# A conditioned state-space and feed-forward block: the feed-forward's scale moved to GpSimd and ScalarE, shift and gate rows in one bank

## The chip, the cores and the metric

The kernel runs on all 8 cores of one Trainium2 chip, one program with different data on each. The metric is device microseconds of the slowest core in one execution; several executions give the median. A profiled execution gives a trace of each core, and the times below are those of the slowest one, counted from its first instruction.

## The reference

For each of 4 sequences (1024 tokens, width D = 512) with one condition vector t:

```
mod = t @ Wm + bm                     # 6 vectors: shift_a, scale_a, gate_a, shift_ff, scale_ff, gate_ff
y_mod = ln(y) * (1 + scale_a) + shift_a
y = y + gate_a * s5(y_mod)            # complex diagonal state space, 128 states, scan over the tokens
scale_c, shift_c = split(t @ Wc + bc)
y_norm = ln(y) * (1 + scale_c) + shift_c
y_mod = y_norm * (1 + scale_ff) + shift_ff
out = y + gate_ff * (gelu(y_mod @ W1 + b1) @ W2 + b2)
```

## The kernel before, in words

Each core has half of a sequence: 512 tokens in 4 tiles of 128, and two halves of 256. For the state that enters it, each core also works on the 512 tokens of the first half of its sequence ("prefix"). The eight condition vectors have names in the code: A1, S1 and GA are scale, shift and gate of the state-space part, F1 and SF scale and shift of the feed-forward, A2 and S2 scale and shift of the condition norm, GF the feed-forward's gate. A vector's weights are 512x512, one DMA of 1 MB each into mod_w.

**Condition vectors.** TensorE makes the rows with a 32-column copy of the condition (cond) as stationary operand, so that the result fills a strip of 32 partitions, all equal. For S1 and for GA (mod_rows, line 576) each of the 4 chunks of D has its strip; ScalarE copies the bank to ff_rows, TensorE turns it into columns (turn_rows, line 600), and VectorE adds the 4 strips (strip_sums, line 1086). For F1, A2, S2 and SF together (ff_modulations, line 610) each vector has its strip and the 4 chunks add up in the bank: 16 products, which the trace shows as 32 instructions, since each product of two f32 operands is two. GF is made late, by VectorE, as a weighted sum along rows with cond_row, the condition on all partitions, which is loaded by a DMA.

**Order of the work.** Every engine has its instructions written out in order, with semaphores between them; nothing is planned at run time. TensorE: transposes of the identity until data is there; the prefix tiles turned; the products with B of the prefix (pre_b_products, line 556), with S1's rows ahead of their last chunk; own tiles turned (turn_x); GA's rows; products with B of the own halves (own_b_product, line 566); C turned and scaled by the gate; the state products of the first half (c_product, line 683); ff_modulations; the normalised tiles turned (turn_y); then the feed-forward, in 30 steps: w1_high and w1_low (lines 725 to 734) of one block of 128 hidden units, then the products with W2 (lines 540 to 542) of two steps before. Weights and activations of the feed-forward are split into a high and a low part, three products for one.

The second half's states are made by VectorE between the first steps: rotate_real(1) in step 0, rotate_imag(1) in step 1, then sums, scan and products, and TensorE's state products of the second half come in step 6. VectorE's own order ahead of that: prefix table, S1's sums, four prefix sums with bank and table, two output tables out_c and out_s between them, the gate's sums, two small operations on the state (prefix_summed), rotation of the first half (rotate_real, rotate_imag, rotate_sum), two scans, states, carry (the state that enters the second half, four operations on one column each), residual, statistics, normalised tiles, the feed-forward's parameters, and its input in high and low parts. In each step VectorE makes h_lo, the low part of the hidden activations, which TensorE's step after next waits for (h_lo_done).

GpSimd makes the angles' tables early, then the low parts of W1's blocks (split_w1, line 440): block 0 after minus_im_ready, block 1 after the first half's tiles are normalised, the others after u2_lo_done. ScalarE makes the high parts (line 804), the copies out of banks, the inputs u1 and half of u_hi, and gelu.

**Transfers** are issued by SP in one order: small, prefix, cond, A1, B, x, S1, GA, C, F1, A2, S2, a first block of W1, SF, the rest of W1's group 0, then W2 and W1 by groups. W2's four groups lie in the memory of A1, S1, GA and F1, so SP waits for a vector's rows before it loads over them. A call of sem.wait_ge stands on the engine's queue: whatever is behind it waits too. In the helpers, side() counts an instruction, settle() waits for all counted ones, then() does both.

```
            pe.wait_ge(pre_u_ready, KD)
            mod_rows(S1, S1_BANKS[0], s1_rows_done)
            pre_b_products(KD - 1)
...
            mod_rows(GA, GATE_BANKS[0], gate_rows_done)
            own_b_product(0, 0)
```

Of the kernel before, what the change touches and what calls it, by code (L numbers as in the profile page):

```python
# [23 lines left out]
P = 128  # L24
# [26 lines left out]
FF_MODS = (F1, A2, S2, SF)  # L51
LN_MODS = (A1, S1)
ON_TENSOR = (*LN_MODS, GA, *FF_MODS)
MODS = 8

STRIP = 32

# [45 lines left out]
def build(nc, gate_row, x_in, prefix_in, cond_in, cond_row_in, small_in, mod_in, rows_in, b_in, c_in, w1_in, w2_in, out):  # L103
    with ExitStack() as ctx:
# [18 lines left out]
        for g in range(GROUPS):  # L123
# [32 lines left out]
        cond = sb("cond", [P, KD, STRIP])  # L156
        ff_rows = sb("ff_rows", [P, D])
# [18 lines left out]
        small_loaded, cond_loaded, cond_row_loaded, b2_loaded = (  # L176
            sem(n) for n in ("small_loaded", "cond_loaded", "cond_row_loaded", "b2_loaded"))
# [5 lines left out]
        s1_rows_done, s1_rows_copied, s1_cols_turned = (  # L183
            sem(n) for n in ("s1_rows_done", "s1_rows_copied", "s1_cols_turned"))
        gate_rows_done, gate_rows_copied, gate_cols_turned = (
            sem(n) for n in ("gate_rows_done", "gate_rows_copied", "gate_cols_turned"))
# [91 lines left out]
        A1_BANKS, S1_BANKS, GATE_BANKS = ((0, 1), (2, 3)), (6, 7), (6, 7)  # L278
# [71 lines left out]
        def _(sp):  # L350
# [21 lines left out]
            for c in FF_MODS[:-1]:  # L372
                load_mod(c)
            sp.dma_start(w1_raw[0][:, :, 0:P], w1_in[0, :, :, 0:P]).then_inc(w1_first_loaded, 16)
            load_mod(FF_MODS[-1])
            sp.dma_start(w1_raw[0][:, :, P:TOK], w1_in[0, :, :, P:TOK]).then_inc(w1_loaded[0], 16)
# [18 lines left out]
            sp.wait_ge(ff_rows_done, 1)  # L395
            load_w2(3)
# [18 lines left out]
        def _(pool):  # L415
# [26 lines left out]
            nc.gpsimd.memset(ones[:], 1.0).then_inc(ones_set, 1)  # L442
            side(nc.gpsimd.iota(grid_i[:, 0:COARSE], pattern=[[FINE, COARSE]], base=0, channel_multiplier=0))
# [27 lines left out]
            add(turns, turns, whole).then_inc(turns_ready, 1)  # L471

# [33 lines left out]

            def split_w1(f, count=1):
# [30 lines left out]
        def _(pe):  # L538
# [64 lines left out]
            def ff_modulations():  # L603

                for c in FF_MODS:
                    pe.wait_ge(mod_loaded[c], 16)
# [835 lines left out]
```

## Time and profile before

| | us |
|---|---|
| median of 3 runs | 150.02 (149.75 to 150.03) |
| the profiled execution, own time | 150.57 |
| span of its slowest core, first to last instruction | 148.8 |
| spans of all 8 cores | 147.0 to 148.8 |
| TensorE busy | 137.4 (92%) |
| VectorE, ScalarE, GpSimd busy | 94.0, 70.9, 42.8 |

The span is that of the profiled execution; its own time is 1.8 us more, and 0.55 more than the median. A row of a timeline gives start, duration, engine, line, operation, out<-in with shapes, the number of merged instructions, and in brackets the idle time ahead of it with what ended it. L974 and L986 are helpers of VectorE, L804, L807 and L810 of ScalarE, L434, L437 and L440 of GpSimd, so their rows are told apart by tile names. PE is TensorE, DVE VectorE, ACT ScalarE, POOL GpSimd, SP the queue that issues transfers.

### The profile page before, as it was taken

The numbers are of one execution on the slowest core, as the hardware profiler recorded it, in microseconds if no ns is written. First come the engines' busy times: TensorE is split into PE (matmuls) and PEld (weight loads), VectorE is DVE, ScalarE is ACT, GpSimd is POOL, SyncE is SP. The second block draws the span as 40 slices with busy tenths as digits, with TensorE's granted clock in tenths as the row PEclk, the third lists the DMA queues.
The fourth block names the chain that finished last, engine by engine and source line by source line (L and its number), as shares of the span: only waits on it lengthen the run. The fifth ranks groups of instructions, "written<-read, shape, count | busy, mean of one in ns | idle before, by whom it ended". The sixth has DMA issues, their size and how long they took to land.

```text
span 148.8 us, 2324 instructions; the slowest of 8 cores (147.0 to 148.8 us)
## 1 busy us (share of the span) xinstructions
PE 137.4 (92%) x824; PEld 111.0 (75%) x824; DVE 94.0 (63%) x265; ACT 70.9 (48%) x154; POOL 42.8 (29%) x74
## 2 busy tenths in 40 slices
PE   2997889999997999999999999999999999999980
PEld 2985424688325989883998998888899899899850
DVE  1978988969998799999799478242231111451162
ACT  3296618788315887743375595432133232232300
POOL 2370683200303496453036430000000079000021
PEclk9999999999999999999999999999999999999999
DMA  7799999999999997894500000000001700021004
GB/s 124 222 273 280 349 366 356 325 302 308 365 339 322 346 322 188 228 282 127 119 22 0 4 0 0 0 0 4 0 0 4 62 10 0 0 82 62 0 0 141
DMA packets 6539, 22.07 MB, mean 148 GB/s; under 512 B 768, under 2 KB 2560, under 8 KB 4736
## 3 DMA queue, kind: packets, MB, share of 16 engines
q1 hardware_dynamic: 6384, 21.80, 48.7%
q8 instruction: 6, 0.10, 0.3%
q10 hardware_dynamic: 144, 0.13, 0.3%
q14 instruction: 5, 0.04, 0.1%
HBM read 20.87 MB, written 1.05 MB: 147 GB/s over the span
## 4 chain that ended last, share of the span: by engine, by line
PE 59%; DVE 14%; ACT 2%; issue 1%; ACTq 0%
PE bank L725 9%; PE bank L726 9%; PE bank L734 9%; PE bank L540 8%; PE bank L541 8%; PE bank L542 8%; DVE z L974 4%; PE bank L683 4%; DVE w_lo L974 3%; PE bank L610 2%; DVE z L1222 2%; DVE x L974 2%; DVE h_lo L974 1%; DVE par L974 1%; PE bank L690 1%
## 5 line engine op out<-in xcount | busy, mean ns | idle before, releaser
L974 DVE TENSOR_TENSOR h_lo<-bank,h_hi 128x256 fp32r<-128x256 f32 (+1 forms) x29 | 12.8, 440 | 40.8 <-ACT h_hi L804 40.8
L440 POOL TENSOR_TENSOR w_lo<-w_raw,w_hi 128x512 fp32r<-128x512 f32 x16 | 21.9, 1380 | 39.5 <-ACT w_hi L804 30.4
L725 PE MATMUL bank<-u_hi,w_hi 128*128 128x256 f32 (+1 forms) x120 | 31.8, 295 | 0.8 <-ACT u_hi L810 0.7
L726 PE MATMUL bank<-u_hi,w_lo 128*128 128x256 f32 (+1 forms) x120 | 31.1, 290 | 0.0
L804 ACT ACTIVATE h_hi<-bank 128x256 fp32r<-128x256 f32 (+1 forms) x29 | 11.6, 399 | 29.3 <-PE bank L542 29.2
L725 PEld LDWEIGHTS bank<-u_hi,w_hi 128*128 128x128 f32 x120 | 22.8, 190 | 3.0 <-issue 1.3
L540 PE MATMUL bank<-w_hi,h_hi 128*128 128x512 f32 x62 | 24.5, 394 | 0.0
L541 PE MATMUL bank<-w_lo,h_hi 128*128 128x512 f32 x62 | 24.4, 394 | 0.0
L542 PE MATMUL bank<-w_hi,h_lo 128*128 128x512 f32 x62 | 24.1, 389 | 0.0
L726 PEld LDWEIGHTS bank<-u_hi,w_lo 128*128 128x128 f32 x120 | 22.9, 191 | 1.4 <-issue 0.2
L938 ACT ACTIVATE bank<-bank,small 128x256 f32<-128x256 f32 (+1 forms) x30 | 13.9, 463 | 20.8 <-PE bank L734 20.8
L804 ACT ACTIVATE w_hi<-w_raw 128x512 fp32r<-128x512 f32 x32 | 18.6, 625 | 4.5 <-DMA w_raw<-h_w 4.5
L734 PE MATMUL bank<-u_lo,w_hi 128*128 128x256 f32 (+1 forms) x120 | 20.0, 290 | 0.0
L734 PEld LDWEIGHTS bank<-u_lo,w_hi 128*128 128x128 f32 x120 | 16.9, 192 | 0.3
L974 DVE TENSOR_TENSOR w_lo<-w_raw,w_hi 128x512 fp32r<-128x512 f32 x16 | 15.1, 946 | 0.5
L542 PEld LDWEIGHTS bank<-w_hi,h_lo 128*128 128x128 f32 x62 | 11.7, 188 | 2.6
L540 PEld LDWEIGHTS bank<-w_hi,h_hi 128*128 128x128 f32 x62 | 11.7, 189 | 1.7
L541 PEld LDWEIGHTS bank<-w_lo,h_hi 128*128 128x128 f32 x62 | 11.7, 189 | 1.5
L623 PE MATMUL bank<-small 128*128 128x128 f32 x56 | 7.9, 314 | 2.9 <-DMA small<-h_small 2.9
L434 POOL TENSOR_TENSOR row_b<-ff_row,row_b 128x512 f32<-128x512 f32 x1 | 1.3, 1288 | 31.4 <-DMA ff_row<-ff_gate_row 31.4
L623 PEld LDWEIGHTS bank<-small 128*128 128x128 f32 x56 | 7.7, 166 | 2.9 <-DMA small<-h_small 2.9
L683 PE MATMUL bank<-c_gated,z 128*128 128x512 f32 x16 | 7.7, 610 | 0.4 <-DVE z L974 0.3
(171 smaller groups left out, 185.0 us busy)
## 6 DMA issues: line engine op xcount, KB each, us to landing
mod_w<-h_mod SPq DMA_DIRECT2D x7, 1024.0 KB, 20.0
w_raw<-h_w SPq DMA_DIRECT2D x7, 1024.0 KB, 19.5
prefix<-h_prefix SPq DMA_DIRECT2D x4, 256.0 KB, 4.5
x<-h_x SPq DMA_DIRECT2D x4, 256.0 KB, 11.9
w_raw<-h_w SPq DMA_DIRECT2D x1, 768.0 KB, 20.9
b_raw<-h_b SPq DMA_DIRECT2D x1, 512.0 KB, 10.6
c_nat<-h_c SPq DMA_DIRECT2D x1, 512.0 KB, 17.5
b_raw<-h_mod SPq DMA_DIRECT2D x1, 512.0 KB, 12.7
```

The lines of the kernel that those rows point to most:

```text
L440: return nc.gpsimd.tensor_tensor(o, a, b, ALU.subtract)
L540: nc.tensor.matmul(dst, w_hi, v_hi, start=first, stop=False)
L541: nc.tensor.matmul(dst, w_hi, v_lo, start=False, stop=False)
L542: return nc.tensor.matmul(dst, w_lo, v_hi, start=False, stop=last)
L623: nc.tensor.transpose(bank[A1_BANKS[0][1]][:, tile(n % KD)], unit, unit)
L683: last = nc.tensor.matmul(tile_bank(i)[:], z[:, 2 + c, tile(i)], c_gated[:, c], start=False, stop=(c == 1))
L725: nc.tensor.matmul(hidden(step), w1_hi[g][:, k, part], u_hi[:, k, tokens(step)], start=(j == 0), stop=False)
L726: nc.tensor.matmul(hidden(step), w1_lo[g][:, k, part], u_hi[:, k, tokens(step)], start=False, stop=False)
L734: last = nc.tensor.matmul(hidden(step), w1_hi[g][:, k, part], u_lo[:, k, tokens(step)], start=False, stop=(j == KD - 1))
L804: return nc.scalar.activation(o, a, ACT.Copy)
L938: nc.scalar.activation(hidden(step), hidden(step), ACT.Gelu_apprx_tanh, bias=small[:, SM_B1 + f:SM_B1 + f + 1]).then_inc(gelu_done, 1)
L974: return nc.vector.tensor_tensor(o, a, b, op)
```

## The change

F1 leaves ff_modulations: its weights come in transposed, GpSimd multiplies each of the 4 chunks of 128x512 in place by cond_row, ScalarE sums each along its rows, and GpSimd adds the bias. cond_row isn't loaded; TensorE makes it by four turns of a broadcast column, and ScalarE copies it. The rows of S1 and GA go to one bank: in cond_one the condition stands in column 0 (for S1) or 1 (for GA) of otherwise zero stationary operands, so both add up in a strip, with one copy, one turn and one sum. They stand behind all four prefix products. In VectorE's order the gate's sums move up behind S1's, and carry moves into step 0. W1's first block is loaded with the second, and GpSimd splits both together. SP waits for f1_summed ahead of the last load of W2.

```diff
-FF_MODS = (F1, A2, S2, SF)
+TURNED = (A2, S2, SF)
+PAIR = (S1, GA)
...
             sp.wait_ge(a1_rows_done, 2)
             load_w2(0)
             load_w1(1)
-            sp.wait_ge(s1_rows_done, 1)
+            sp.wait_ge(pair_rows_done, 1)
             load_w2(1)
             load_w1(2)
-            sp.wait_ge(gate_rows_done, 1)
             load_w2(2)
-            sp.dma_start(cond_row[:], cond_row_in).then_inc(cond_row_loaded, 16)
...
             sp.wait_ge(ff_rows_done, 1)
+            sp.wait_ge(f1_summed, KD)
             load_w2(3)
...
+            side(nc.gpsimd.memset(cond_one[:], 0.0))
...
+            pool.wait_ge(cond_loaded, 16)
+            for r in range(len(PAIR)):
+                nc.gpsimd.tensor_copy(cond_one[:, r, :, r], cond[:, :, r]).then_inc(cond_spread, 1)
...
+            pool.wait_ge(cond_row_ready, 1)
+            pool.wait_ge(mod_loaded[F1], 16)
+            for k in range(KD):
+                chunk = mod_w[:, F1, k * D:(k + 1) * D]
+                mul(chunk, chunk, cond_row[:]).then_inc(f1_products, 1)
...
             pool.wait_ge(minus_im_ready, 1)
-            split_w1(0)
-            pool.wait_ge(y_normed, HTILES)
-            for f in range(1, W1_BEFORE_INPUT):
+            for f in range(W1_BEFORE_INPUT):
                 split_w1(f)
+            pool.wait_ge(f1_summed, KD)
+            f1_cols = slice(F1 * KD, (F1 + 1) * KD)
+            add(mcol[:, f1_cols], mcol[:, f1_cols], small[:, f1_cols]).then_inc(f1_ready, 1)
...
+            def pair_rows():
+
+                pe.wait_ge(cond_spread, len(PAIR))
+                for r, c in enumerate(PAIR):
+                    pe.wait_ge(mod_loaded[c], 16)
+                    for k in range(KD):
+                        strip = slice(k * STRIP, (k + 1) * STRIP)
+                        last = nc.tensor.matmul(bank[PAIR_BANKS[0]][strip, :], cond_one[:, r, k],
+                                                mod_w[:, c, k * D:(k + 1) * D], start=(r == 0), stop=(r == len(PAIR) - 1))
+                last.then_inc(pair_rows_done, 1)
...
             pe.wait_ge(cond_loaded, 16)
+            for k in range(KD):
+                last = nc.tensor.transpose(bank[A1_BANKS[1][1]][:, tile(k)], cond[:, k, 0:1].to_broadcast([P, P]), unit)
+            last.then_inc(cond_turned, 1)
...
-            for k in range(KD - 1):
+            for k in range(KD):
                 pre_b_products(k)
-            pe.wait_ge(pre_u_ready, KD)
-            mod_rows(S1, S1_BANKS[0], s1_rows_done)
-            pre_b_products(KD - 1)
+            pair_rows()
             pe.wait_ge(a1_ready, 2)
-            pe.wait_ge(s1_rows_copied, 1)
-            turn_rows(S1_BANKS[1], s1_cols_turned)
...
             for n, i in enumerate(X_ON_VECTOR):
                 pe.wait_ge(x_late_normed, n + 1)
                 turn_x(i)
+            pe.wait_ge(pair_rows_copied, 1)
+            turn_rows(PAIR_BANKS[1], pair_cols_turned)
             for n, i in enumerate(X_ON_SCALAR):
                 pe.wait_ge(x_normed, n + 1)
                 turn_x(i)
-            mod_rows(GA, GATE_BANKS[0], gate_rows_done)
+            pe.wait_ge(s1_ready, 2)
             own_b_product(0, 0)
-            pe.wait_ge(gate_rows_copied, 1)
-            pe.wait_ge(s1_ready, 2)
-            turn_rows(GATE_BANKS[1], gate_cols_turned)
...
+            act.wait_ge(cond_turned, 1)
+            copy(cond_row[:], bank[A1_BANKS[1][1]][:]).then_inc(cond_row_ready, 1)
             for n in range(2):
                 copy_a1(n)
...
             act.wait_ge(a1_cols_turned, 2)
-            act.wait_ge(s1_rows_done, 1)
-            copy(ff_rows[:], bank[S1_BANKS[0]][:]).then_inc(s1_rows_copied, 1)
+            act.wait_ge(pair_rows_done, 1)
+            copy(ff_rows[:], bank[PAIR_BANKS[0]][:]).then_inc(pair_rows_copied, 1)
             act.wait_ge(near_table_ready, 2)
...
             for f in range(W1_BEFORE_INPUT):
                 split_w1(f)
+            for k in range(KD):
+                act.wait_ge(f1_products, k + 1)
+                chunk = mod_w[:, F1, k * D:(k + 1) * D]
+                nc.scalar.activation(chunk, chunk, ACT.Copy, accum_out=mcol[:, F1 * KD + k:F1 * KD + k + 1])\
+                    .then_inc(f1_summed, 1)
...
-            dve.wait_ge(s1_cols_turned, 1)
-            strip_sums(S1, S1_BANKS[1])
+            dve.wait_ge(pair_cols_turned, 1)
+            pair_sums()
             add(params(S1), mods(S1), bias(S1)).then_inc(s1_ready, 1)
             add(u1[:, :, HTOK], mods(S1), bias(S1)).then_inc(s1_ready, 1)
+            then(add(dcol[:, 0:KD], mods(GA), bias(GA)))
+            mul(dcol[:, KD:2 * KD], dcol[:, 0:KD], d_col).then_inc(skip_ready, 1)
...
-            dve.wait_ge(gate_cols_turned, 1)
-            strip_sums(GA, GATE_BANKS[1])
-            then(add(dcol[:, 0:KD], mods(GA), bias(GA)))
-            mul(dcol[:, KD:2 * KD], dcol[:, 0:KD], d_col).then_inc(skip_ready, 1)
+            settle()
+            settle()
...
                 if h == 0:
-                    dve.wait_ge(dve_step, steps[0] - 2)
+                    settle()
...
             minus_im_states(0)
-            carry()
...
             dve.wait_ge(cols_biased, 1)
+            dve.wait_ge(f1_ready, 1)
             side(mul(params(A2), mods(F1), mods(A2)))
...
                 if step == STATES_SECOND_AT:
                     rotate_real(1)
+                    carry()
```

## Rows read from the trace of the kernel before

**Rows 1.** The page: busy time of TensorE, and its granted clock in 40 slices.

```profile
PE 137.4 (92%) x824; PEld 111.0 (75%) x824; DVE 94.0 (63%) x265; ACT 70.9 (48%) x154; POOL 42.8 (29%) x74
...
PEclk9999999999999999999999999999999999999999
```

**Rows 2.** The chain of waits, 31 to 49 us: start, duration, what.

```profile
31.87 0.76 DVE z L974 x2
...
37.50 3.88 PE bank L683 x8
41.38 3.62 PE bank L610 x32
...
46.58 0.73 DVE par L974
...
48.32 0.36 PE bank L725
```

**Rows 3.** VectorE's timeline, 26 to 47 us.

```profile
26.02 0.17 DVE L1086 TENSOR_REDUCE mcol<-bank 128x4 f32<-128x16 f32 x1
...
26.40 0.68 DVE L986 SCALAR_TENSOR_TENSOR z<-bank,pre_c 128x512 f32<-128x512 f32 x1
...
27.62 0.47 DVE L986 SCALAR_TENSOR_TENSOR out_c<-cos,col,part_c 128x256 f32<-128x256 f32 x1
...
31.13 0.17 DVE L1086 TENSOR_REDUCE mcol<-bank 128x4 f32<-128x16 f32 x1 [1.42 <-PE bank L600]
...
46.36 0.19 DVE L974 TENSOR_TENSOR mcol<-bank,small 128x16 f32<-128x16 f32 x1 [0.42 <-PE bank L618]
```

**Rows 4.** TensorE's timeline, 16 to 24 us.

```profile
16.20 5.39 PE L556 MATMUL bank<-pre_u,b_raw 128*128 128x512 f32 x12 [0.70 <-ACT pre_u L807]
22.56 1.06 PE L576 MATMUL bank<-mod_w,cond 128*32 128x512 f32 x8 [0.97 <-DMA mod_w<-h_mod]
```

**Rows 5.** ScalarE's timeline, 13 to 29 us.

```profile
13.68 0.81 ACT L804 ACTIVATE ff_rows<-bank 128x256 f32<-128x256 f32 x2 [0.77 <-PE bank L586]
...
23.75 0.60 ACT L804 ACTIVATE ff_rows<-bank 128x512 f32<-128x512 f32 x1 [0.35 <-PE bank L576]
24.49 0.51 ACT L807 ACTIVATE pre_c<-pre_s,col 128x256 f32<-128x256 f32 x1
...
26.95 1.93 ACT L810 ACTIVATE u<-bank,par 128x256 f32<-128x256 f32 x4 [0.76 <-PE bank L648]
```

**Rows 6.** SP's issues of GA and F1, each with its microseconds to landing.

```profile
8.50 0.58 SPq L352 DMA_DIRECT2D mod_w<-h_mod  x1
mod_w<-h_mod SPq DMA_DIRECT2D x1, 1024.0 KB, 16.4
...
9.68 0.62 SPq L352 DMA_DIRECT2D mod_w<-h_mod  x1
mod_w<-h_mod SPq DMA_DIRECT2D x1, 1024.0 KB, 20.0
```

**Rows 7.** GpSimd and VectorE beside each other (page's group, then timelines).

```profile
L434 POOL TENSOR_TENSOR row_b<-ff_row,row_b 128x512 f32<-128x512 f32 x1 | 1.3, 1288 | 31.4 <-DMA ff_row<-ff_gate_row 31.4
...
52.56 1.33 DVE L974 TENSOR_TENSOR w_lo<-w_raw,w_hi 128x512 fp32r<-128x512 f32 x1
53.29 1.76 POOL L440 TENSOR_TENSOR w_lo<-w_raw,w_hi 128x512 fp32r<-128x512 f32 x1
53.82 0.41 DVE L974 TENSOR_TENSOR z<-bank,cos 128x256 f32<-128x256 f32 x1
...
57.21 1.29 POOL L440 TENSOR_TENSOR w_lo<-w_raw,w_hi 128x512 fp32r<-128x512 f32 x1 [0.45 <-ACT w_hi L804]
57.26 1.53 DVE L974 TENSOR_TENSOR z<-z 128x256 f32<-128x256 f32 x1
```

**Rows 8.** VectorE's h_lo of step 1, and TensorE's start of step 3.

```profile
54.48 0.41 DVE L974 TENSOR_TENSOR h_lo<-bank,h_hi 128x256 fp32r<-128x256 f32 x1
...
55.45 0.28 PE L725 MATMUL bank<-u_hi,w_hi 128*128 128x256 f32 x1
```

More of the change, by code:

```diff
@@ L156, in build @@
         cond = sb("cond", [P, KD, STRIP])
+        cond_one = sb("cond_one", [P, len(PAIR), KD, STRIP])
         ff_rows = sb("ff_rows", [P, D])
@@ L174, in build @@
         bank = [ctx.enter_context(nc.psum_tensor(f"bank{m}", [P, TOK], F32)) for m in range(8)]
-        small_loaded, cond_loaded, cond_row_loaded, b2_loaded = (
-            sem(n) for n in ("small_loaded", "cond_loaded", "cond_row_loaded", "b2_loaded"))
+        small_loaded, cond_loaded, b2_loaded = (sem(n) for n in ("small_loaded", "cond_loaded", "b2_loaded"))
+        cond_turned, cond_row_ready = sem("cond_turned"), sem("cond_row_ready")
+        f1_products, f1_summed, f1_ready = sem("f1_products"), sem("f1_summed"), sem("f1_ready")
         prefix_loaded = [sem(f"prefix_loaded{i}") for i in range(TILES)]
@@ L569, in own_b_product @@
                         last.then_inc(b_done, 1)
-            def mod_rows(c, to, done):
-                pe.wait_ge(mod_loaded[c], 16)
-                for k in range(KD):
-                    strip = slice(k * STRIP, (k + 1) * STRIP)
-                    last = nc.tensor.matmul(bank[to][strip, :], cond[:, k], mod_w[:, c, k * D:(k + 1) * D],
-                                            start=True, stop=True)
-                last.then_inc(done, 1)
+            def pair_rows():
[7 more added lines that the diff above has]
+                last.then_inc(pair_rows_done, 1)
             def a1_rows(n):
@@ L879, in _ @@
             own_input(0)
-            act.wait_ge(s1_cols_turned, 1)
-            act.wait_ge(gate_rows_done, 1)
-            copy(ff_rows[:], bank[GATE_BANKS[0]][:]).then_inc(gate_rows_copied, 1)
             own_input(1)
@@ L928, in _ @@
             act.wait_ge(ff_rows_done, 1)
-            copy(ff_rows[:], bank[FF_ROW_BANK][:]).then_inc(ff_rows_copied, 1)
+            used = slice(0, len(TURNED) * STRIP)
+            copy(ff_rows[used], bank[FF_ROW_BANK][used]).then_inc(ff_rows_copied, 1)
             for f in range(W2_AHEAD):
@@ L1081, in _, with pair_sums @@
                 normalize(prefix, prefix, i, TILES + i).then_inc(pre_late_normed, 1)
-            def strip_sums(c, from_bank):
-                parts = bank[from_bank][:].rearrange("p (k j r) -> p k j r", k=KD, r=STRIP)[:, :, :, 0]
-                then(nc.vector.tensor_reduce(mods(c), parts, mybir.AxisListType.X, ALU.add))
+            def pair_sums():
+                parts = bank[PAIR_BANKS[1]][:].rearrange("p (k j r) -> p r k j", k=KD, r=STRIP)[:, 0:len(PAIR)]
+                both = mcol[:, PAIR[0] * KD:(PAIR[-1] + 1) * KD].rearrange("p (r k) -> p r k", k=KD)
+                then(nc.vector.tensor_reduce(both, parts, mybir.AxisListType.X, ALU.add))
             def a1_sums(n):
```

38 lines of the change are left out of this document (19 added, 19 removed).

## The prediction

> **What bounds the kernel now.** I read the page first: TensorE is busy for 92% of the span [rows 1], under a clock that is granted in full. From 48.32 us on it does the feed-forward's products one behind the other. So what happens after 48.3 us changes the time only if it makes TensorE wait, and what happens before changes it by as much as it moves that start. Then the chain of waits: ahead of the feed-forward it runs through VectorE's rotation of the first half (31.87), the state products of line 683 (37.50, 3.88 us), the feed-forward's modulation rows of line 610 (41.38, 3.62 us) and VectorE's parameter chain to the first feed-forward matmul at 48.32 [rows 2]. Third, VectorE's timeline from 26 to 32 us: it is the engine that sets 31.87. It works on the prefix sums from 26.40, then idles 1.42 us until the gate's columns are turned at 31.13 [rows 3]. That wait the change removes. Fourth, how VectorE and GpSimd stand against each other, because the change gives GpSimd four new products [rows 7].
>
> I write T for the start of the state products (37.50 now) and W for the first feed-forward matmul (48.32 now).
>
> **The pair of rows, and T without any collision.** S1's rows start at 22.56, behind their transfer [rows 4]; with PAIR one row set waits for GA too. GA is issued at 8.50 and lands 16.4 us later, at 24.90 [rows 6]. TensorE has by then done all four prefix products (16 instructions at 5.39/12 = 0.45 us from 16.20, to 23.4 [rows 4]) and S1's eight strips, so it waits some 0.5 us and starts GA's strips at about 25.0. From the start of such a row set to ScalarE's copy is 23.75 - 22.56 = 1.19 us now: the copy starts at 26.2 instead of 23.75, and ScalarE's scaled tables, which stand behind it in its order, at 26.66 in place of 24.49 (the copy's 0.60 less a little overlap) [rows 5]. VectorE's sums came 1.53 us after those tables began (26.02 against 24.49 [rows 3, 5]), so they move to 28.19, a delay of 2.17 us. Behind them: 0.38 to the end of the sums, two gate operations that were at 31.3 before and cost about 0.36, the prefix products and output tables 26.40 to 29.71 = 3.31, two small state operations 0.25. That makes 32.48 for the rotation instead of 31.87: **+0.6**. The 1.42 us idle and the old gate step pay for most of the 2.17. The settle() in rotate_imag adds one small wait, at most 0.1. Own-half products stay ahead: ScalarE's inputs start at about 28.7 and take 1.93/4 = 0.48 us a chunk [rows 5], so the second product of the half ends near 33.6, when it is first wanted.
>
> **The four products on GpSimd.** A product of 128x512 takes 1.29 us there [rows 7]. They start when F1 is in: issued 9.68, 20.0 us to landing, 29.7 [rows 6]; GpSimd is otherwise free. Four fill 29.75 to 35 or later, and this is where VectorE does its prefix work (28.9 to 32.2) and its rotation. What the rows show: a VectorE operation with both operands in SBUF that starts inside a GpSimd product waits for it. z<-z, started at 57.26 against a product at 57.21 to 58.50, took 1.53 us; one of the same size with an operand from a bank (z<-bank,cos at 53.82, inside the product that began at 53.29) took 0.41. It goes the other way too: that product at 53.29 took 1.76 because it waited for the w_lo that VectorE had begun at 52.56 [rows 7]. Of VectorE's work in question, out_c and out_s (out_c at 27.62 now, 1.22 us behind the first prefix sum [rows 3]) and the two small state operations have both operands in SBUF; the products with a bank and the rotations have not. Step by step, with turns alternating: out_c comes at 30.15 inside product one and ends at 31.4; product two, already waiting, runs to 32.5, so out_s ends at 32.9 instead of 30.9; product three overlaps bank work; the state pair comes at 34.1, just after product four has begun, and ends at 35.3 to 35.4. The rotation starts at 35.5 instead of 32.48: **+3.0**. If VectorE keeps the port for neighbouring instructions, out_s follows out_c at once, the state pair waits for product three only, and it is +1.9. Bounds: 0 (nothing collides) to 3.6 (every product hits). I take 3.0: the product that began at 53.29 got the port about 0.14 us before the w_lo's end (55.05 less 1.29 is 53.76, against 53.89 [rows 7]), earlier than VectorE's next instruction had started (53.82).
>
> The Trainium skill, "SBUF — State Buffer", section "Who interferes with whom", says that such a VectorE instruction and a GpSimd instruction that reads SBUF exclude each other and that whichever issues first has the ports for the whole instruction. By that rule product two, issued before out_s, goes first, and the sum is the one with 3.0; by the row alone 1.9 stays possible. The trace agrees on the blocking and has no row with two such VectorE instructions in succession against a waiting product.
>
> T is then 37.50 + 0.6 + 0.1 + 3.0 = 41.2. TensorE has nothing left from about 38 on and waits.
>
> **From T to W.** Line 610's rows lose F1: 3.62 x 8/32 = 0.9 less. But the normalised tiles leave VectorE only 8.44 us after T, and the columns are added at 46.36, after an idle of 0.42 [rows 2, 3]: so 0.42 of the 0.9 counts. Then the parameter operation at 46.58 took 0.73 us [rows 2], both operands in SBUF, beside GpSimd's second split; that split now lies right after the first, long before, and it takes 0.16 like its neighbours. Together some 1.0, of which the turn of the last normalised tile leaves 0.87: **-0.87**. VectorE waits for f1_ready there; ScalarE's four sums (at about 0.7 us each an estimate from its 0.60 copy of that size [rows 5]) run from 40 to 43, in a stretch where it idles now, and GpSimd's addition follows its two splits, before T + 4.5. Those splits fall at T + 1 to T + 3.6 beside work with banks or one operand.
>
> **carry, moved.** It leaves a place where it was covered (the next operation waited for a product anyhow) and goes between rotate_real(1) and h_lo of step 1. That h_lo starts at 54.48 and TensorE's step 3, which needs it, at 55.45 [rows 8]: with 0.41 for itself there is about 0.55 of room. Alone, carry's four operations take under 0.5. But GpSimd is then in its run of splits [rows 7], and all four have both operands in SBUF: the first waits for the split to end at 55.05, the last two for the one behind it, to 56.3. h_lo ends near 56.75, TensorE waits **+1.3**. Bounds 0 (no split there) and 1.9 (each pair waits a split); +0.5 if VectorE keeps the port.
>
> **At nothing:** the four turns of cond stand in TensorE's wait for the first tiles; cond_row's copy of 0.6 fits ScalarE's idle 0.77 at 13.68 [rows 5], and if not, it delays a copy by under 0.1. The memset and two small copies on GpSimd fall before its tables, while it idles. On SP, w1's first piece is 256 KB larger, so SF lands some 0.8 us later (1.5 MB from GA to F1 took 4.8 us [rows 6]); line 610 does not wait for it at 41.38 now, and would start at 45. The dropped cond_row transfer came last of its group. f1_summed is past long before the last w2 load.
>
> **Sum:** 0.6 + 0.1 + 3.0 - 0.87 + 1.3 = +4.1 us. The profiled execution took 150.57 (span 148.8), 0.55 over the median 150.02; the sum is a difference within its span, so I add it to the median: 154.2.
>
> **Rivals.**
> (a) VectorE keeps the port for successive instructions: 0.6 + 0.1 + 1.9 - 0.87 + 0.5 = +2.2, 152.3. For it: nothing shows the alternation with two in succession. Against: the 0.14 us above.
> (b) TensorE's clock falls while it waits for T. Now the granted clock is full throughout [rows 1] and the longest wait of TensorE between 16.2 and 31.9 us in these rows is 0.97 us [rows 4]; here it would be 3 us. If the state products run at the lower of the two levels, 1.2 instead of 2.4 GHz, their 3.88 double: up to 158. The Trainium skill, "TensorE: Matmul & The Clock Gate", section "Part 1: The HAM clock gate", says that an idle array is throttled; no stretch of this trace shows it.
> (c) Faster: GpSimd's products cost VectorE nothing, because they fall beside its bank work alone, and carry stays within its room. Then T moves by 0.7 and W by 0.7 - 0.87 = -0.17; with GA's transfer in by 24.4, when S1's strips end, the 0.6 goes as well: 149.3. The point that decides is VectorE's wait for GpSimd between 29.7 and 35 us: over 0.5 us in sum the change no longer gains. For it: only four of VectorE's operations there have both operands in SBUF. Against: two of them stand side by side, less than one product behind the transfer's end.
> (d) The same with GA landing as now: 149.9, no difference.
>
> **Chances.** Forecast (alternating turns) 0.48, (a) 0.22, (b) 0.10, (c) 0.12, (d) 0.08. A difference of 0.2% (0.3 us) is about what a measurement of this kernel can tell from none. Faster 0.12, same 0.08, slower 0.80. The forecast's own range is 152.8 to 155.5. The range 150.0 to 156.0 takes in the forecast, (a), some of (d) and half of (b).
>
> **What would show it.** Right: S1's sums near 28.2; out_c and out_s at over 0.8 us each beside GpSimd's products; the rotation at 34.5 to 35.5; state products near 41; line 610 at 2.7 us; the parameter operation at 0.16; a TensorE wait on h_lo near the third step. Wrong: out_c at 0.47 beside a running product, products before 29 or after 36, or the first state product before 39.

## The result, and the profile after

The change makes the kernel slower: 168.75 us median of 6 (168.57 to 170.2) against 149.95 of the kernel before beside it, ratio 1.130 [1.125, 1.135]. The prediction said slower, by 4 us; it is 19. An execution is called *fallen* below when the mean granted clock of at least two cores is under 0.90; the kernel before has such executions too (1 of 6 here, left out of the ratio), the change has nothing else (6 of 6), so the ratio sets fallen executions against unfallen ones.

The page of the profiled execution (168.67 us, span 166.9, core 7), TensorE's busy time and granted clock:

```profile
PE   3998996994999989999999999999999999999990
...
PEclk9999999987588888888888888888888888888888
```

The busy row looks as before; the second row does not [rows 1]: from the ninth slice (33 us) on the clock is no longer full, and it stays at 8 to the end. Spans and clocks of the cores:

```profile
core 0: 166.3 us, clock 0.853
core 1: 166.0 us, clock 0.847
core 2: 153.0 us, clock 0.989
core 3: 154.4 us, clock 0.989
...
core 5: 151.7 us, clock 0.997
core 6: 166.4 us, clock 0.845
core 7: 166.9 us, clock 0.845
```

Two pairs of neighbours have fallen, four cores have not. So this one execution holds both: core 5, the only core at full clock throughout, shows what the change costs by itself, core 7 what the clock adds. By stretches, first core 7, then core 5 (window, its length, each engine's busy time and instructions, PEclk, DMA share, GB/s):

```profile
25.00:34.80 9.80, 8.44 (x55) 7.50 (x52) 8.27 (x21) 9.11 (x21) 6.54 (x12) 1.00 0.96 316
35.00:41.00 6.00, 3.22 (x15) 1.98 (x13) 5.74 (x17) 5.88 (x15) 0.00 (x0) 0.81 0.99 324
41.30:44.50 3.20, 3.20 (x5) 1.14 (x5) 1.38 (x2) 0.00 (x0) 2.38 (x3) 0.50 0.97 353
44.80:150.00 105.20, 104.18 (x553) 87.79 (x552) 55.54 (x125) 42.55 (x92) 25.73 (x17) 0.81 0.24 72
...
70.00:110.00 40.00, 40.00 (x199) 33.83 (x198) 26.38 (x55) 19.51 (x42) 11.35 (x8) 0.81 0.19 50
...
34.00:40.00 6.00, 3.36 (x23) 2.64 (x22) 5.83 (x17) 5.42 (x14) 0.00 (x0) 1.00 1.00 309
40.00:50.00 10.00, 9.56 (x48) 3.84 (x47) 7.22 (x25) 3.15 (x10) 2.65 (x3) 1.00 1.00 340
...
70.00:110.00 40.00, 39.91 (x224) 33.56 (x223) 25.50 (x55) 19.26 (x41) 7.99 (x7) 1.00 0.04 14
```

In the same 40 us of unbroken feed-forward, core 7 gets 199 matmuls done and core 5 224, with TensorE busy all the time on both. Core 7 is at full clock up to 34.8 us, falls to 0.81 right behind that, has a spell of 0.50, the lower of the two levels (1.2 GHz), around 41.3 to 44.5 us behind its wait, and is at 0.81 from 44.8 us to the end. TensorE's timelines, core 7 and then core 5:

```profile
28.78 5.43 PE L581 MATMUL bank<-u,b_raw 128*128 128x257 f32 x24 [1.36 <-ACT u L825]
...
39.97 5.78 PE L698 MATMUL bank<-c_gated,z 128*128 128x512 f32 x8 [2.78 <-DVE z L994]
45.68 4.41 PE L627 MATMUL bank<-mod_w,cond 128*32 128x512 f32 x24
...
28.83 5.43 PE L581 MATMUL bank<-u,b_raw 128*128 128x257 f32 x24 [1.36 <-ACT u L825]
...
39.52 3.88 PE L698 MATMUL bank<-c_gated,z 128*128 128x512 f32 x8 [2.64 <-DVE z L994]
43.33 3.63 PE L627 MATMUL bank<-mod_w,cond 128*32 128x512 f32 x24
...
50.00 0.36 PE L740 MATMUL bank<-u_hi,w_hi 128*128 128x256 f32 x1 [0.37 <-ACT u_hi L825]
...
58.50 0.39 PE L740 MATMUL bank<-u_hi,w_hi 128*128 128x256 f32 x1 [1.21 <-DVE h_lo L994]
```

T, the start of the state products, is the row of line 698, W the row at 50.00 (53.40 on core 7). On core 5, T to W is 10.48 us (10.82 before), and from W to the last matmul's end at 147.58 it is 97.58 (96.09 before). On core 7 these are 13.43 and 109.34. The clock thus costs core 7 2.9 + 11.8 = 14.7 us, and everything else in the change 18.1 - 14.7 = 3.4 (spans 166.9 and 148.8), as on core 5 (151.7 against 148.4, 3.3). The own halves' 24 products of line 581 stand in one row now; in the kernel before the gate's turn stood behind the first 8 of them.

The three terms of the forecast, in the trace after. VectorE and GpSimd on core 7, where GpSimd's four products took 1.27, 1.45, 1.46 and 1.28 us and began at 28.84, 30.06, 31.47 and 32.90:

```profile
28.41 0.69 DVE L1006 SCALAR_TENSOR_TENSOR z<-bank,pre_s 128x512 f32<-128x512 f32 x1
...
29.02 1.36 DVE L1006 SCALAR_TENSOR_TENSOR out_c<-cos,col,part_c 128x256 f32<-128x256 f32 x1
30.31 1.49 DVE L1006 SCALAR_TENSOR_TENSOR out_s<-sin,col,part_s 128x256 f32<-128x256 f32 x1
...
33.12 1.07 DVE L994 TENSOR_TENSOR state<-state 128x1 f32<-128x1 f32 x1
...
28.84 5.34 POOL L437 TENSOR_TENSOR mod_w<-mod_w,cond_row 128x512 f32<-128x512 f32 x4 [2.40 <-DMA mod_w<-h_mod]
```

out_c took 0.47 before [rows 3]; out_c and out_s now hold 1.3 to 1.5 each, the state operation (one column) 1.07, and the product with a bank keeps its 0.69. out_s did not follow out_c at once, it ended at 31.80, behind the second product's end at 31.51: the turns alternate. (On cores 0, 2 and 3 out_c came so late, at 31.4 to 31.6, that the products were over before out_s, which took 0.47 there.) The parameter chain and carry, VectorE on core 5:

```profile
48.36 0.18 DVE L994 TENSOR_TENSOR mcol<-bank,small 128x12 f32<-128x12 f32 x1 [0.41 <-PE bank L635]
48.58 0.16 DVE L994 TENSOR_TENSOR par<-mcol 128x4 f32<-128x4 f32 x1
...
56.17 0.65 DVE L994 TENSOR_TENSOR state<-z,sin 128x1 f32<-128x1 f32 x2
56.85 1.26 DVE L1006 SCALAR_TENSOR_TENSOR state<-z,cos,state 128x1 f32<-128x1 f32 x2
58.03 0.41 DVE L994 TENSOR_TENSOR h_lo<-bank,h_hi 128x256 fp32r<-128x256 f32 x1
```

The parameter operation fell from 0.73 to 0.16 us, but the idle time ahead of mcol is 0.41, as it was 0.42 [rows 3]: nothing came of line 627's shorter list of products. carry's four operations push h_lo, and TensorE waits 1.21 us for it at 58.50.

### The profile page after: what moved, and what is told of

It is laid out like the page before. It is cut to its first block, busy times and chain, and to the rows that moved or that the text cites. A ratio compares the mean times of both kernels' runs of the same rounds, so it can differ in the third digit from the quotient of the medians.

```text
span 166.9 us, 2323 instructions; the slowest of 8 cores (151.7 to 166.9 us)
## 1 busy us (share of the span) xinstructions
PE 154.0 (92%) x816; PEld 124.6 (75%) x816; DVE 95.1 (57%) x264; ACT 73.2 (44%) x162; POOL 49.0 (29%) x82
## 4 chain that ended last, share of the span: by engine, by line
PE 74%; DMA 10%; DVE 7%; SPq 4%; ACT 2%; issue 2%; DVEq 0%; ACTq 0%
PE bank L740 10%; PE bank L741 10%; PE bank L555 10%; PE bank L556 10%; PE bank L557 10%; PE bank L749 10%; DMA mod_w<-h_mod 10%; PE bank L698 6%; PE bank L581 4%; PE bank L627 3%; DVE z L994 2%; SPq L370 2%; PE bank L705 1%; DVE state L1006 1%; SPq L365 1%
## 5 line engine op out<-in xcount | busy, mean ns | idle before, releaser
L740 PE MATMUL bank<-u_hi,w_hi 128*128 128x256 f32 (+1 forms) x120 | 35.3, 321 | 1.0 <-DVE h_lo L994 0.7
L741 PE MATMUL bank<-u_hi,w_lo 128*128 128x256 f32 (+1 forms) x120 | 34.3, 312 | 0.0
L740 PEld LDWEIGHTS bank<-u_hi,w_hi 128*128 128x128 f32 x120 | 26.3, 219 | 3.7 <-DVE h_lo L994 1.2
L741 PEld LDWEIGHTS bank<-u_hi,w_lo 128*128 128x128 f32 x120 | 26.3, 219 | 1.6 <-issue 0.3
L556 PE MATMUL bank<-w_lo,h_hi 128*128 128x512 f32 x62 | 26.9, 434 | 0.0
L555 PE MATMUL bank<-w_hi,h_hi 128*128 128x512 f32 x62 | 26.9, 434 | 0.0
L557 PE MATMUL bank<-w_hi,h_lo 128*128 128x512 f32 x62 | 26.8, 432 | 0.0
L749 PEld LDWEIGHTS bank<-u_lo,w_hi 128*128 128x128 f32 x120 | 19.0, 220 | 0.4
L698 PE MATMUL bank<-c_gated,z 128*128 128x512 f32 x16 | 10.2, 796 | 2.8 <-DVE z L994 2.8
L994 DVE TENSOR_TENSOR w_lo<-w_raw,w_hi 128x512 fp32r<-128x512 f32 x16 | 11.9, 744 | 0.7
```

The source lines that it names most:

```text
L555: nc.tensor.matmul(dst, w_hi, v_hi, start=first, stop=False)
L556: nc.tensor.matmul(dst, w_hi, v_lo, start=False, stop=False)
L557: return nc.tensor.matmul(dst, w_lo, v_hi, start=False, stop=last)
L698: last = nc.tensor.matmul(tile_bank(i)[:], z[:, 2 + c, tile(i)], c_gated[:, c], start=False, stop=(c == 1))
L740: nc.tensor.matmul(hidden(step), w1_hi[g][:, k, part], u_hi[:, k, tokens(step)], start=(j == 0), stop=False)
L741: nc.tensor.matmul(hidden(step), w1_lo[g][:, k, part], u_hi[:, k, tokens(step)], start=False, stop=False)
```

## The experiments

The kernel before ran beside each group, and its times and fallen executions stand in the heading, since they differ from chip to chip.

### First chip: which part brings the clock down (before there 149.6 to 150.2; 1 of 7 executions fallen)

**e1_f1_on_tensor**: the change without the four products and sums, F1 back in ff_modulations; the pair of rows, the order of TensorE and carry stay.

```diff
-TURNED = (A2, S2, SF)
+TURNED = (F1, A2, S2, SF)
...
-                mul(chunk, chunk, cond_row[:]).then_inc(f1_products, 1)
...
-                nc.scalar.activation(chunk, chunk, ACT.Copy, accum_out=mcol[:, F1 * KD + k:F1 * KD + k + 1])\
-                    .then_inc(f1_summed, 1)
```

> The changed kernel with F1's rows back on TensorE: no products on GpSimd, no sums on ScalarE. Theory L (the clock falls to 0.81 because GpSimd's four products run while the other engines are busy): granted clock 1.00 on all cores, the state products start at about 38.2 us, 151 to 152 us in all (0.7 late at the state products, 0.3 back, 1.4 for carry). Theory G (it falls because TensorE stops for 1.4 to 2.4 us at 28 us and starts again): that wait is still there, 0.81 on several cores from about 35 us, 164 to 168 us. Line 610's rows (now four vectors again) take 3.6 us as with three.

**e2_pair_undone**: the other half of the change alone. S1's and the gate's rows, copies, turns and their places in TensorE's order are as before; the products on GpSimd and carry stay.

```diff
-            for k in range(KD):
-                pre_b_products(k)
-            pair_rows()
+            for k in range(KD - 1):
+                pre_b_products(k)
+            pe.wait_ge(pre_u_ready, KD)
+            mod_rows(S1, S1_BANKS[0], s1_rows_done)
+            pre_b_products(KD - 1)
...
             own_b_product(0, 0)
+            pe.wait_ge(gate_rows_copied, 1)
+            pe.wait_ge(s1_ready, 2)
+            turn_rows(GATE_BANKS[1], gate_cols_turned)
             own_b_product(0, 1)
```

> The changed kernel with S1's and GA's rows in two sets and in the old order; F1 stays on GpSimd and ScalarE. Theory L: 0.81 on several cores from about 35 us, 164 to 168 us. Theory G: TensorE's wait at 28 us is gone, and only the one ahead of the state products (some 2 us) is left; clock 1.00 at 35 us, 152 to 154 us. Under both, out_c, out_s and the state pair wait for the products, so the state products start 1 to 2 us later than before.

**e3_carry_back**: the change with carry at its old place.

```diff
                     rotate_real(1)
-                    carry()
...
             real_states(0)
             minus_im_states(0)
+            carry()
```

> The changed kernel with carry at its old place, behind minus_im_states(0). My account: TensorE's wait of 1.2 us on h_lo in step 3 goes, and on cores with full clock the stretch from the first feed-forward matmul to the last is 96.1 us in place of 97.6; the clock is as in the changed kernel (0.81 on several cores), so 1.5 to 2 us less than it, 166.5 to 168. If carry has nothing to do with that wait: 97.6 stays.

**e4_fill_gaps**: the change with 14 and 22 transposes of the identity added in TensorE's two waits (for the own input and for T).

```diff
+            for n in range(14):
+                nc.tensor.transpose(bank[PAIR_BANKS[0]][:, tile(n % KD)], unit, unit)
             pe.wait_ge(s1_ready, 2)
             own_b_product(0, 0)
...
             pe.wait_ge(c_ready, 2)
+            for n in range(22):
+                nc.tensor.transpose(bank[C_BANK][:, tile(n % KD)], unit, unit)
             pe.wait_ge(states_ready, 1)
```

> The changed kernel with 14 transposes of the identity ahead of the own halves' products and 22 ahead of the state products, into banks that are free, so that TensorE does not stop there. Theory G: granted clock 1.00 on all cores, 152 to 154.5 us (the mechanism without the clock). Theory L: 0.81 on several cores as in the changed kernel, 165 to 169 us; only the spells at 0.5 go.

Measured: e1 165.2 us, 6 of 6 fallen. e2 153.7 (1 of 5 fallen, at 167.6), ratio 1.025 [1.022, 1.027]. e3 168.3, 6 of 6, ratio 1.126 [1.121, 1.131]. e4 168.0, 5 of 6; the one that did not fall took 155.6. In e1's profiled execution one die fell whole, the other not at all:

```profile
core 3: 149.8 us, clock 1.000
core 4: 162.7 us, clock 0.852
core 5: 163.2 us, clock 0.851
```

What follows: the products on GpSimd do not bring the clock down (e1 falls without them, e2 hardly falls with them; that answers theory L of the expectations), and neither does the wait for the own input or for T, which theory G blames (e4 fills both, on the cores that fell without a rest, and they fall; e2 starts T at a median of 39.3 us over its cores, as late as the change's 39.8, and hardly falls; e1 starts it at 37.2 and falls). It is in what e1 keeps and e2 undoes: the pair of rows with its new order. Beside it, e2 and e1 give the other sizes without the clock: T later by 2.7 us with the products alone (39.3 against 36.6 of the kernel before, medians over the cores), and by 0.6 with the pair alone. In e2 other operations meet the products than in the change: out_c and out_s keep 0.48 on most cores, and the gate's small operations and a state operation wait in their place (1.19 and 1.24 us on core 0). In e3 the cores that did not fall need 96.1 us from W to the end of the last matmul, in e1, e2 and on core 5 of the change 97.5 to 97.6: carry costs 1.5. The whole of e3 came out only 0.4 us under the change, not the 1.5 to 2 expected; the median T is 0.5 later in its trace (40.3).

One thing in e3's trace does not fit what follows below. Its cores 4 and 5 are at 0.81 from 24.2 and 24.4 us on, to the end, right behind the prefix's products, among the pair's strips, and 5 us ahead of the own halves' products, which are slowed by it (core 4, timeline and window):

```profile
16.43 7.11 PE L571 MATMUL bank<-pre_u,b_raw 128*128 128x512 f32 x16 [0.70 <-ACT pre_u L822]
...
29.31 6.58 PE L581 MATMUL bank<-u,b_raw 128*128 128x257 f32 x24 [0.91 <-ACT u L825]
...
24.50:29.30 4.80, 3.90 (x32) 2.62 (x25) 2.47 (x12) 3.34 (x8) 2.06 (x12) 0.81 1.01 327
```

Its cores 6 and 7 fall at 35.7 and 35.5 us, behind the own halves' products, as in the change.

### Second chip: which run of products (before there 149.7 to 150.5; 3 of 7 fallen)

The new order has two longer runs: the 16 prefix products (7.11 us, in the old order S1's strips stood behind 12 of them) and the 24 own ones. Theory U in the expectations blames them. All but the last kernel have F1 back on TensorE as in e1.

**f1_own_broken**: four transposes of the identity between the first 8 and the other 16 own products.

```diff
             own_b_product(0, 0)
+            for k in range(KD):
+                nc.tensor.transpose(bank[PAIR_BANKS[0]][:, tile(k)], unit, unit)
             own_b_product(0, 1)
```

> The kernel of e1 (pair of rows, F1 on TensorE) with four transposes of the identity between the first and the second product of the own half, where the old order had the gate's turn. Theory U (the clock falls to 0.81 after a long unbroken run of f32 products on TensorE, and the run that does it is that of the own halves, 5.4 us, at whose end the clock fell): clock 1.00, 151 to 152 us. If it is the prefix run of 7.1 us with the strips behind it, or the strips themselves (theory S): 0.81 on several cores and 165 us as in e1.

**f2_pair_before_last**: the pair's rows ahead of the prefix's last chunk, the own run unbroken.

```diff
-            for k in range(KD):
+            for k in range(KD - 1):
                 pre_b_products(k)
             pair_rows()
+            pre_b_products(KD - 1)
```

> The kernel of e1 with the pair's 16 strips ahead of the last prefix chunk, as S1's stood before: the prefix run is 5.4 us, then strips, then 2 us; the own halves stay unbroken. Theory U with the prefix run: clock 1.00, 150.5 to 152.5 us. Theory U with the own halves' run, or theory S: 0.81 and 164 to 166 us.

**f3_both**: both edits.

> The kernel of e1 with both edits of the two kernels ahead of this. Theory U in either form: clock 1.00, 150.5 to 152.5 us. Theory S (16 strips in one go are enough): 0.81 and 164 to 166 us.

**f4_before_unbroken**: the kernel before, without a part of the change, in the new order.

```diff
-            for k in range(KD - 1):
+            for k in range(KD):
                 pre_b_products(k)
-            pe.wait_ge(pre_u_ready, KD)
             mod_rows(S1, S1_BANKS[0], s1_rows_done)
-            pre_b_products(KD - 1)
...
             own_b_product(0, 0)
-            pe.wait_ge(gate_rows_copied, 1)
-            pe.wait_ge(s1_ready, 2)
-            turn_rows(GATE_BANKS[1], gate_cols_turned)
             own_b_product(0, 1)
             own_b_product(1, 0)
+            pe.wait_ge(gate_rows_copied, 1)
+            pe.wait_ge(s1_ready, 2)
+            turn_rows(GATE_BANKS[1], gate_cols_turned)
```

> The kernel before, without any of the change, with S1's rows behind all four prefix chunks and the gate's turn behind all of the own halves' first three products, so that both runs are as long as in the changed kernel. Theory U: 0.81 on several cores and 165 us or more (full clock: some 3 us later than before, 152 to 154, since the gate's columns come 3 us later). Theory S: clock 1.00 and 152 to 154 us.

Measured: f1 152.8 us, 0 of 4 fallen, ratio 1.018 [1.012, 1.024]; f2 2 of 5 fallen, the others 152.7; f3 153.4, 0 of 4, 1.022 [1.019, 1.026]; f4 167.3, 4 of 4, 1.115 [1.108, 1.123]. So the order alone, in the kernel before, brings the clock down, without the pair's 16 strips (f4 has none of them, and f3, which has them, does not fall, so theory S is out), and breaking the own run keeps it up. f2, whose own run is unbroken, does not fall more often than the kernel before on this chip (2 of 5 and 3 of 7), so it leaves the prefix's run a share.

### Third chip: nothing decided (before there 152.96, 152.5 to 154.6)

**g1_change_broken**: the whole change with f1's four transposes. **g3_behind_run**: e1 with the same transposes behind the own run, so that the work added is the same and the run is not broken.

```diff
             own_b_product(0, 1)
             own_b_product(1, 0)
+            for k in range(KD):
+                nc.tensor.transpose(bank[PAIR_BANKS[0]][:, tile(k)], unit, unit)
```

> The changed kernel, whole, with four transposes of the identity between the first and the second product of the own half. Theory U: in most executions the clock stays at 1.00 (or falls to 0.50 for some us while TensorE waits for the state products), 153.5 to 156 us: that is the change without the fall to 0.81, and what is left of its loss is the wait for the products (2 to 3 us) and carry's (1.5). If the four transposes have nothing to do with it: 0.81 and 168 us as in the changed kernel.

> The kernel of e1 with the same four transposes behind the third product of the own halves, so the same work without a break in the run of 5.4 us. Theory U: 0.81 on several cores in most executions, 165 us as in e1. If any added light work or the shifted timing is what kept the clock up: 1.00 and 152 to 153 us.

**g2_before_w1_early**: the kernel before with the change's early load and split of W1's first two blocks.

> The kernel before with one part of the change alone: W1's first two blocks in one load, and GpSimd splits both at once behind minus_im_ready. The parameter operation then no longer waits for a split (0.73 to 0.16 us); the inputs are bounded next by the turned tiles. Expected 149.4 to 149.7 us, 0.3 to 0.6 less than before; if the turned tiles already set it, no difference.

Measured: g1 158.1 us, 1.025 [1.017, 1.034]; g3 155.9, 1.016 [1.008, 1.024]; g2 153.9, 1.000 [0.995, 1.005]. On this chip no kernel fell to stay: mean clocks were 0.94 to 0.98 on most cores, of the kernel before too. In all three traces cores go to 0.81 at 20.5 to 24.3 us, during or behind the prefix's products and ahead of the own ones, and come back after 6 to 15 us; g2, whose two runs are both broken, does so on six of its eight cores. The control therefore says nothing here, and is repeated below. g2's gain of 0.3 to 0.6 did not show; the shorter parameter operation is too small for this spread, so g2 leaves that term open.

### Fourth chip: with and without the break, side by side (before there 149.6 to 150.4; 1 of 7 fallen)

h1 is e1 again, h2 is f1, h3 is g3, h4 is g1.

> The first experiment's kernel again (F1 back on TensorE; the two rows' products and the own halves' products each in one unbroken run), so that it stands on one chip with the two kernels below. Theory U (unbroken runs of f32 products bring the clock to 0.81 until the end): 165 us, ratio 1.10, granted clock 0.81 from 34 to 36 us to the end on one die or on both. Rival C (the chip alone decides whether the clock falls): 152.5 to 153, like the broken ones beside it.

> The same with four transposes of the identity between the own halves of the first and of the second product. Theory U: 152.8 us, ratio 1.018, clock 1.0 to the end on nearly all cores. Rival C: the same time as the kernel without the break, within 0.5%, whatever that is here.

> The control: the same four transposes, but behind the own halves' last product, so that the run stays unbroken and the work added is the same. Theory U: 165 us, ratio 1.10, like the kernel without them. Rival W (it is the added work or the later time of T that keeps the clock, not where it stands): 152.8, like the broken one.

> The change itself with the four transposes inside the run. Theory U: no lasting fall of the clock; without it the change keeps its own costs, T 2 to 3 us later, 0.3 back in the rows of the feed-forward, 1.5 for the carry: 153.5 to 155, ratio 1.023 to 1.035. If GpSimd's and VectorE's added work brings the clock down by another way: 165 or more.

Measured: h1 3 of 4 fallen (165.5 to 168.5; the other 151.8). h2 0 of 4, 152.4, ratio 1.017 [1.015, 1.019]. h3 2 of 4 (165.3 and 166.6; the others 152.2). h4 1 of 4 (172.6); the others 155.7 to 156.2, 1.041 [1.039, 1.044]. TensorE's timeline of the own products in h1 and in h2:

```profile
29.36 5.43 PE L571 MATMUL bank<-u,b_raw 128*128 128x257 f32 x24 [1.36 <-ACT u L815]
```

```profile
29.68 1.97 PE L571 MATMUL bank<-u,b_raw 128*128 128x257 f32 x8 [1.36 <-ACT u L817]
31.49 0.60 PE L668 MATMUL bank<-small 128*128 128x128 f32 x4
31.93 3.63 PE L571 MATMUL bank<-u,b_raw 128*128 128x257 f32 x16
```

0.60 us of other work in the run, or the same behind it: none fallen against two of four. With four executions each that is a hint, so the question is put to the kernel before itself below. (h1's profiled execution is the one of four that did not fall.)

h4 shows a second thing. None of its profiled cores is at 0.81, but three of them have this (TensorE, core 7):

```profile
40.38 5.37 PE L700 MATMUL bank<-c_gated,z 128*128 128x512 f32 x8 [2.59 <-DVE z L996]
45.68 3.63 PE L627 MATMUL bank<-mod_w,cond 128*32 128x512 f32 x24
```

After a wait of 2.59 us the state products take 5.37 us in place of 3.88; the granted clock there is 0.50, the lower level:

```profile
40.40:43.70 3.30, 3.30 (x4) 1.40 (x5) 0.93 (x3) 1.84 (x7) 2.25 (x2) 0.50 1.02 314
45.70:49.00 3.30, 3.30 (x25) 0.87 (x24) 2.87 (x12) 0.00 (x0) 0.00 (x0) 1.00 1.02 333
```

Line 627 is at full clock again. That is the prediction's rival (b), for 1.5 us. Core 4 waits 2.49 us and has no such spell.

### Fifth chip: one turn moved in the kernel before (before there 149.6 to 150.3; 3 of 11 fallen)

k1 moves the gate's turn alone (the second half of f4's diff), k2 S1's rows alone (its first half), k3 is f4 again. Nothing is added or left out in any of them.

> The kernel before with one thing moved: the gate row's turn stands behind the own halves' last product, so that their 24 f32 products run unbroken; the prefix's run stays broken. Theory U with the own halves' run as the one that counts (the control's break stood there): 166 to 168 us in most executions, ratio 1.10 to 1.12, clock 0.81 from 35 to 48 us to the end; else 149.7 to 151. Theory U with the prefix's run as the one that counts: 149.7 to 151 in as many executions as the kernel before.

> The kernel before with only the other thing moved: S1's rows stand behind all four chunks of the prefix, so that the 16 prefix products run unbroken; the own halves' run stays broken by the gate's turn. Own halves' run counts: 149.7 to 151 us in as many executions as the kernel before. Prefix's run counts: 166 to 168 in most.

> Both moved, the earlier kernel again, so that it stands on the same chip as the two. Theory U: 167 us in most or all executions (4 of 4 before), ratio 1.115. If the chip alone decides: as the kernel before, 149.7 to 151 in most.

Measured: k1 166.1 us (165.4 to 166.5), 6 of 6 fallen, ratio 1.105 [1.101, 1.109]. k2 150.6, 1 of 7 fallen, 1.004 [1.003, 1.006]. k3 167.2, 8 of 8, 1.113 [1.110, 1.116]. The pages' clock rows of k1 and of k2:

```profile
PEclk9999999995988888888888888888888888888887
```

```profile
PEclk9999999999999999999999999999999999999999
```

and TensorE's timelines, k1 (core 4) and k2 (core 1):

```profile
27.62 5.46 PE L566 MATMUL bank<-u,b_raw 128*128 128x257 f32 x24
32.92 0.60 PE L600 MATMUL bank<-small,ff_rows 128*128 128x128 f32 x4
34.81 1.55 PE L668 MATMUL bank<-small,c_nat 128*128 128x128 f32 x8 [1.29 <-ACT c_nat L807]
```

```profile
16.61 7.11 PE L556 MATMUL bank<-pre_u,b_raw 128*128 128x512 f32 x16 [0.70 <-ACT pre_u L805]
...
28.88 2.00 PE L566 MATMUL bank<-u,b_raw 128*128 128x257 f32 x8
30.72 0.60 PE L600 MATMUL bank<-small,ff_rows 128*128 128x128 f32 x4
31.15 3.63 PE L566 MATMUL bank<-u,b_raw 128*128 128x257 f32 x16
```

k2 has the long prefix run and keeps the clock; k1 has the long own run and loses it. So in the kernel before it is the place of the gate's turn that decides. That the length of the own run is the reason is the reading that fits best, not a thing shown: k1's later turn also delays C's scaling (the wait of 1.29) and T, to a median of 40.5 us. Against these delays as the cause speak e1 and h1 (T at 37.2 and 37.6, 9 of 10 fallen) and e2 (T at 39.3, 1 of 5); against the own run as the only cause speak e3's cores 4 and 5, f2, and the early falls on the third chip. Counted over all chips but the third, the kernels with the own products in one run fell in 48 of 55 executions (the change, e1, e3, e4, f2, f4, h1, h3, k1, k3), those with the run broken in 3 of 28 (e2, f1, f3, h2, h4, k2), the kernel before, whose run the gate's turn breaks, in 9 of 38.

Of k1's 16 us, 3.9 are the later T (36.6 to 40.5) and 12.2 the feed-forward at 0.81 (96.1 to 108.3 from W to the end of the last matmul).

Not settled: why the run matters. In the change it takes 5.43 us at full clock on core 5 and core 7 alike, and the fall comes behind it: at 34.7 to 36.2 us in the change, but at 45 to 48 in k1, whose run ends at 33, among the modulation rows; in e3 one pair fell ahead of it. What the 0.60 us inside it change in this was not found, nor why one pair of cores falls and its neighbours do not.

## Why the prediction was wrong

| step | forecast | measured, by |
|---|---|---|
| pair of rows, on T | +0.7 | +0.6 to +1.0, T's median in e1 and h1 (37.2, 37.6) against 36.6 |
| products on GpSimd, on T | +3.0 | +2.1 to +2.5 (change against h1 and e1), +2.7 (e2 against before); +2.8 in the three operations of core 7 |
| T to W | -0.87 | -0.34 (10.82 to 10.48) |
| carry | +1.3 | +1.5 (96.1 to 97.6; e3 gives it back) |
| clock | 0; up to +4 in rival (b) | +14.7 on core 7 |

**The step that failed** is the one that says that what happens after 48.3 us changes the time only if it makes TensorE wait, together with rival (b). The page's clock row [rows 1] was read as a property of the kernel that the change leaves alone, so the feed-forward's clock stands in the sum at nothing, and the only way in which the clock could fall was a wait for T, for as long as the products behind it. The runs showed another fall in its place: the wait does give the lower level, for 1.5 us (h4), but the order of TensorE's own work ahead gives 0.81 until the end, 11.8 us in the feed-forward alone on core 7, and 14.7 with the stretch from T to W. The gate's turn enters the prediction as a wait of VectorE that goes away; that taking it from between TensorE's own products could cost anything had no price in the sum and no rival.

The Trainium skill, "TensorE: Matmul & The Clock Gate", "Part 1", "Seeing it yourself", names a third clock, 13/16 of full, that a current limit gives to a whole die once three of its cores run dense matmuls, and that lasts as long as the load. The trace of the change agrees with the number (0.81) and with its lasting to the end of the feed-forward. It differs on who falls: cores 0 and 1 here, not 2 and 3 of their die; the kernel before runs the same feed-forward on all eight cores at 1.00; and on the third chip 0.81 came and went under the same load (g2).

**A second step** missed by its size: line 610's rows were to get a quarter shorter. They took 3.63 us for 24 instructions, as 3.62 for 32 [rows 2]. The strips of a chunk run side by side: each chunk is two rounds, eight in all, and 3.62/8 is 0.45 us a round, as much as one product of 128x512 takes in the prefix's run (7.11/16 = 0.44). A strip fewer in each round saves no time, and the 0.42 in the sum was zero. e1, with all four vectors on TensorE, goes from T to W in 10.5 us too.

**What held**, and where by luck. The collision with alternating turns (out_s 1.49 behind out_c 1.36), the parameter operation at 0.16 and carry's wait at the third step, 1.21 us, came as described. The products began 0.9 us or more before the 29.75 worked out (28.84 on core 7, 27.7 at the earliest), ahead even of the 29 us that the prediction names as a sign of being wrong; the last was still in the way of the state operation on the five cores 1 and 4 to 7. The pair's delay has the right size by another route: on core 7 the pair's 16 strips stand from 22.90 to 25.08 us, where the second eight were to wait for their transfer until 25.0, and the sums came at 27.1 and not at 28.2; and the +0.6 to +1.0 is one between medians, where the forecast started from a slow core (T at 37.50; the cores of the kernel before lie at 36.0 to 37.5). The unfallen executions on the fourth chip fit the sum: h4 takes 155.7 to 156.2, the slowest core of its profiled execution is one with the slow state products, and without their 1.5 us it is the forecast's 154.2 to 154.7, of which some 0.4 is the four added transposes (T of h2 against h1). But the sum agrees in part because misses cancel: products that cost 0.3 to 0.9 less than forecast, against 0.5 that line 610 did not give back. Rivals (a), (c) and (d) are out: out_s waited, and no term was free.

The change as meant, then, has a loss of its own of some 4 us; no version of it tried beat the kernel before. Its early load of W1 alone (g2) makes no difference, 1.000 [0.995, 1.005]; with the pair, carry and a broken own run (h2) it is 1.017 [1.015, 1.019].

## What to carry to other kernels

In this kernel a clock row at full hung on the order in which TensorE works, it was not a given: a change that moves or takes out TensorE work ahead of a long dense stretch needs a rival in which the whole stretch runs at a lower granted clock (here 12% on 97.5 us), even if each moved piece is off the critical path. To see it, read spans and clocks core by core first: cores that did not fall, in the same execution, give the change's own price. And before counting a saving in instructions, look whether they run side by side: divide the group's time by its rounds, not by its instructions.

## What was not expected of the hardware

- Moving one group of four transposes (0.60 us) in TensorE's order, with no other edit, took the kernel before from 150.1 to 166.1 us on one chip (6 of 6 fallen; 12.2 of the 16 us by the clock).
- The granted clock falls on neighbouring pairs (0 and 1, 2 and 3, 4 and 5, 6 and 7) to 0.81 and, on all chips but the third, does not come back before the end; at 0.81 the feed-forward takes 109.3 us for 97.6, a factor of 1.12, while the 24 own products take 6.58 for 5.43, a factor of 1.21 (e3, core 4).
- One pair can fall behind the prefix's products and another, in the same execution, behind the own ones (e3: 24 and 36 us).
- Chips differ: on the third one no execution stayed at 0.81, but cores went to it for 4 to 15 us at a time, most had a mean of 0.94 to 0.98, and the kernel before took 152.96 us there.
- A VectorE operation of one column takes 1.07 us, for 0.16, when it comes behind the start of a 128x512 GpSimd product.
